# Graph attention on one core: carried sums, zeroed table and store queue replaced, gathers issued pair by pair

### Which function is being tuned?

```python
q = (x @ Wq + bq).reshape(N, H, D)
k = (x @ Wk + bk).reshape(N, H, D)
v = (x @ Wv + bv).reshape(N, H, D)
e = (edge_attr @ We).reshape(-1, H, D)
k_e = k[src] + e
v_e = v[src] + e
alpha = einsum('ehd,ehd->eh', q[dst], k_e) / sqrt(D)
a = exp(alpha - segment_max(alpha, dst)[dst])
out = segment_sum(a * v_e, dst) / segment_sum(a, dst)      # per node
x_r = x @ Wskip + bskip
beta = sigmoid(concat([out, x_r, out - x_r]) @ Wbeta)
out = beta * x_r + (1 - beta) * out
out = x + relu(layernorm(out) * ln_gamma + ln_beta)
result = layernorm(x + out)
```

### What was edited?

- The carry is gone: no shifted matmul, no `fade`, no `shift`. The first row of each group's sums goes to `first_tab`, the other 127 rows to the sums table, and a step behind the edge stage gathers the rows that groups share, adds the first rows, scaled, by 16 matmuls and scatters the result.
- The exponential of a pair uses the running maximum of four pairs earlier (`LAG = 4`), kept for each pair in `used_b`.
- The sums table is no longer zeroed in 11 transfers; two of its blocks are.
- The stores move from SP's queue to ACT's.
- The edge programs are written out for all 196 pairs in place of loops, and the order of the steps on each engine is another.
- POOL takes its indices from `src_all` directly, and waits for the landing of each pair's eight gathers.

```diff
-            def gather(q, par, reuse):
+            def gather(q):
+                par = q % 2
                 for u in range(2):
                     s = 2 * par + u
-                    if reuse:
+                    if q >= 2:
                         pool.wait_ge(kve_ok, 2 * q + u - 3)
-                    else:
-                        pool.wait_ge(idx_ok, q + 1)
-                    pool.sem_inc(slot_free, 1)
                     for t in range(TILES_G):
+                        tile = (2 * q + u) * TILES_G + t
                         pool.indirect_dma_start(
                             out=kv[:, s, t, :], out_offset=None, in_=kv_tab[:, :],
-                            in_offset=bass.IndirectOffsetOnAxis(
-                                ap=idx[:, par, u * TILES_G + t:u * TILES_G + t + 1], axis=0),
+                            in_offset=bass.IndirectOffsetOnAxis(ap=src_all[:, tile:tile + 1], axis=0),
                         ).then_inc(kv_ld[s], 16)
+                for u in range(2):
+                    pool.wait_ge(kv_ld[2 * par + u], 16 * TILES_G * (q // 2 + 1))
...
-                with pool.Fori(1, rounds) as i:
-                    for k in range(ROUND):
-                        gather(ROUND * i + k, k % 2, True)
+                for q in range(PAIRS):
+                    gather(q)
+                pool.wait_ge(sums_st, 16 * GROUPS)
+                for k in range(FK):
+                    pool.indirect_dma_start(out=base[:, k, :], ... in_=sum_tab[:, :], ...).then_inc(base_ld, 16)
+                pool.wait_ge(put_ok, 1)
+                pool.wait_ge(fix_ok, FK)
+                for k in range(FK):
+                    pool.indirect_dma_start(out=sum_tab[:, :], ... in_=base[:, k, :], ...).then_inc(fix_st, 16)

 # PE, one pair
-                    pe.matmul(sum_ps[u][:, 0:AC], hot_en[:, s, t, :], wv[:, s, t, :], start=(t == 0), stop=False)
-                pe.wait_ge(shift_ok, g + 1)
-                pe.wait_ge(sums_ok, g + 1)
-                pe.matmul(sum_ps[u][:, 0:AC], shift[:, u, :], sums[:, (s + 3) % 4, :],
-                          start=False, stop=True).then_inc(sum_ok, 1)
+                    mm = pe.matmul(sum_ps[u][:, 0:AC], hot_en[:, s, t, :], wv[:, s, t, :], start=(t == 0),
+                                   stop=(t == TILES_G - 1))
+                mm.then_inc(sum_ok, 1)
...
+            def step(q, par, i, sums=True, first_use=False, last=False, top=True, spread=True):
+                if sums:
+                    for u in range(2):
+                        node_sums(q - 1, 1 - par, u, first_use)
                 if not last:
+                    for u in range(2):
+                        edge_part(q + 1, 1 - par, u, i + par, False)
+                if top:
+                    top_row(q - 1, 1 - par)
+                if spread:
+                    max_spread(q - LAG + 1, 1 - par, q - LAG + 2)
                 if not last:
+                    for u in range(2):
+                        q_spread(q + 1, 1 - par, u, i + par, False)

 # ACT, one pair
+            def store(q, par, u, first_use=False):
+                g = 2 * q + u
+                w0 = act.value_load(dst_all[0:1, bass.ds(g * TILES_G, 1)], min_val=0, max_val=N_NODES)
+                act.wait_ge(sums_ok, g + 1)
+                if first_use and u == 0:
+                    act.wait_ge(zero_st, 32)
+                else:
+                    act.wait_ge(sums_st, 16 * g)
+                act.dma_start(later_rows[bass.ds(w0, P - 1), :], sums[1:P, 2 * par + u, :]).then_inc(sums_st, 16)
+                if u == 1:
+                    act.dma_start(first_tab[...], sums[0:1, 2 * par:2 * par + 2, :]).then_inc(rows_st[par], 16)
+
+            def step(q, par, i, first=None):
+                stores = first is None or first >= 2
+                if stores:
+                    for u in range(2):
+                        sums_out(q - 2, par, u, i - 1 if first is None else None)
+                if first is None:
+                    maximum_out(q - LAG, bass.ds(q, 1))
+                edge_distance(q, 0, first == 0)
+                edge_one_hot(q, par, 0, first is None or first >= 2)
+                edge_distance(q, 1, first == 0)
+                if stores:
+                    store(q - 2, par, 0, first == 2)
...
+                weights(q, par, q - LAG + 2 if first is None else 1, first is None or first >= 2)
+                edge_one_hot(q, par, 1, first is None or first >= 2)
+                if stores:
+                    store(q - 2, par, 1)

 # DVE, one pair
+            def step(q, par, i, first=None, ahead=True):
+                reuse = first is None or first >= 2
                 for u in range(2):
+                    keys_values(q, par, u, i, reuse)
+                for u in range(2):
+                    products(q, par, u, first == 0)
+                if first is None or first >= 3:
+                    pair_max(q - 2, par, q - 3 if first is None else None)
                 for u in range(2):
                     logits(q, par, u)
+                pair_top(q, par, reuse)
...
+                if ahead:
+                    for u in range(2):
+                        node_one_hot(q + 2, par, u, i + 1)
+                for u in range(2):
+                    weighted(q, par, u, reuse)
```

More of the change, by code:

```diff
@@ L43 @@
 PAIR = TILES_Q * P
+FP = PAIRS // 2
+FK = GROUPS // FP
+LAG = 4
 EPS = 1e-5
@@ L55, with build @@
 ZERO_W = BLOCKS * AC // ZERO_DMAS
-def build(nc, xT, x, eaT, srcT, dstT, dst, w, out):
+def build(nc, xT, x, eaT, srcT, dstT, dst, edgeT, w, out):
     ctx = ExitStack()
@@ L257, in build @@
         wv_ok = sem("wv_ok")
-        shift_ok = sem("shift_ok")
+        rows_st = [sem(f"rows_st{p}") for p in range(2)]
+        load_free = sem("load_free")
+        edge_ld = sem("edge_ld")
+        gap_ok = sem("gap_ok")
+        again_ok = sem("again_ok")
+        put_ok = sem("put_ok")
+        mask_ok = sem("mask_ok")
+        lower_ok = sem("lower_ok")
+        end_ok = sem("end_ok")
+        negs_ok = sem("negs_ok")
+        scales_ok = sem("scales_ok")
+        firsts_ld = sem("firsts_ld")
+        firsts_ok = sem("firsts_ok")
+        base_ld = sem("base_ld")
+        fix_mm = sem("fix_mm")
+        fix_ok = sem("fix_ok")
+        fix_st = sem("fix_st")
         sums_st = sem("sums_st")
@@ L387, in load, with load_row, load_queries @@
+            def load_row(q):
+                if q >= 2:
                     sp.wait_ge(hotne_ok, 2 * q - 2)
+                sp.dma_start(row_b[:, q % 2, :], rel_row[:, q * PAIR:(q + 1) * PAIR].to_broadcast([P, PAIR])
+                             ).then_inc(row_ld[q % 2], 16)
+            def load_queries(q):
+                nodes = [window(2 * q + u) for u in range(2)]
+                if q >= 2:
                     sp.wait_ge(q_ok, 2 * q - 2)
-                sp.dma_start(ea[:, par, :], eaT[:, bass.ds(q * PAIR, PAIR)]).then_inc(ea_ld[par], 16)
@@ L390, in load @@
-                sp.dma_start(row_b[:, par, :], rel_row[:, bass.ds(q * PAIR, PAIR)].to_broadcast([P, PAIR])
-                             ).then_inc(row_ld[par], 16)
+                    sp.sem_inc(load_free, 1)
                 for u in range(2):
[L393 to L401, removed]
-                    else:
[L403 to L407, removed]
@@ L409, in _ @@
-            with sp.If(grouped):
[L410 to L416, removed]
-                sp.wait_ge(zeros_ok, 1)
[L418 to L432, removed]
-                    for k in range(ROUND):
-                        load(ROUND * i + k, k % 2, True)
-                        store(ROUND * i + k - 3, (k + 1) % 2)
+                    sp.dma_start(q_win[:, 2 * (q % 2) + u, :], q_tab[bass.ds(nodes[u], P), :]
+                                 ).then_inc(qw_ld[q % 2], 16)
@@ new lines, in _ @@
+            with sp.If(grouped):
+                for q in range(2):
+                    load_edges(q)
+                    load_row(q)
+                    load_queries(q)
+                sp.wait_ge(zeros_ok, 1)
+                for row in (0, ROWS - P):
+                    sp.dma_start(sum_tab[row:row + P, :], zeros[:, 0:AC]).then_inc(zero_st, 16)
+                load_row(2)
+                for q in range(2, PAIRS):
+                    load_edges(q)
+                    load_queries(q)
+                    if q + 1 < PAIRS:
+                        load_row(q + 1)
@@ L436, in _ @@
                 first_x()
-                for q in range(PAIRS - 3, PAIRS):
-                    store(q, q % 2)
+                for p in range(2):
+                    sp.wait_ge(rows_st[p], 16 * (PAIRS // 2))
+                sp.dma_start(firsts[:, :, :], first_tab.rearrange("(p k) c -> p k c", k=FK)).then_inc(firsts_ld, 16)
                 sp.wait_ge(sums_st, 16 * GROUPS)
+                sp.wait_ge(fix_st, 16 * FK)
             with sp.Else():
@@ L537, in _ @@
             with pool.If(grouped):
[L538 to L541, removed]
-                with pool.Fori(1, rounds) as i:
```

(169 more changed lines are left out.)

180 lines of the change are left out of this document (71 added, 109 removed).

### What does the profiler show before the change?

How to read it: one execution, slowest core, us unless ns; L and a number is a source line. 1 busy time by engine, 2 the same in 40 slices (tenths; PEclk the granted TensorE clock), 3 DMA queues, 4 the chain that set the end, 5 groups by cost and what they waited for, 6 DMA issues and landing times.

```text
span 3084.3 us, 53847 instructions
## 1 busy us (share of the span) xinstructions
PE 2025.2 (66%) x11372; PEld 1839.3 (60%) x11372; DVE 1912.6 (62%) x4469; ACT 1037.9 (34%) x3208; POOL 1709.5 (55%) x1677
## 2 busy tenths in 40 slices
PE   7566666766666666666667666666666666666773
PEld 3365565666656656666666666665666666566542
DVE  6465666655656666565666565665665566656897
ACT  0133333333333333333333333333333333334354
POOL 0455555555555555555555555655555555554576
PEclk9777777777777777777777777777777777777555
DMA  8855555454545554545554555544454455545343
GB/s 275 291 163 152 149 154 159 144 154 143 151 148 148 155 157 143 157 144 150 153 157 145 158 149 151 159 144 148 150 152 149 147 153 147 154 147 152 106 123 88
DMA packets 319931, 475.78 MB, mean 154 GB/s; under 512 B 46812, under 2 KB 215900, under 8 KB 319806
## 3 DMA queue, kind: packets, MB, share of 16 engines
q1 hardware_dynamic: 244640, 269.88, 28.3%
q0 software_dynamic: 75264, 205.62, 22.8%
HBM read 414.83 MB, written 60.48 MB: 154 GB/s over the span
## 4 chain that ended last, share of the span: by engine, by line
another core or an unknown queue 37%; PE 20%; issue 14%; ACT 12%; DVE 11%; ACTq 2%; DMA 2%; SPq 1%; DVEq 1%; POOL 0%; POOLq 0%
ACT dist_en L794 7%; PE e_ps L671 6%; PE q_ps L684 4%; PE sum_ps L711 4%; ACT hot_en L803 2%; PE max_ps L698 2%; PE sum_ps L708 2%; DVE logit L1233 1%; ACT sums L832 1%; DVE n_bn L1258 1%; DVE logit L1250 1%; DMA xt_buf<-xT 1%; DVE logit L1027 1%; DVE hot_ne L1082 1%
## 5 line engine op out<-in xcount | busy, mean ns | idle before, releaser
L531 POOL DMA_INDIRECT kv<-kv_tab,idx x1568 | 1560.3, 995 | 1213.6 <-DVE kve L1008 736.1
L1008 DVE TENSOR_TENSOR kve<-kv,e_ps 128x1024 f32<-128x1024 f32 x392 | 478.8, 1221 | 596.5 <-remote 398.2
L711 PE MATMUL sum_ps<-sums,shift 128*128 128x136 f32 x784 | 216.9, 367 | 739.8 <-ACT sums L832 650.4
L832 ACT COPY sums<-sum_ps 128x136 f32<-128x136 f32 x392 | 106.9, 273 | 1562.6 <-remote 1254.2
L684 PE MATMUL q_ps<-q_win,hot_ne 128*128 128x128 f32 x3136 | 619.5, 377 | 0.6 <-issue 0.6
L711 PEld LDWEIGHTS sum_ps<-sums,shift 128*128 128x128 f32 x784 | 151.7, 240 | 769.2 <-issue 769.1
L684 PEld LDWEIGHTS q_ps<-q_win,hot_ne 128*128 128x128 f32 x3136 | 576.5, 284 | 4.0 <-issue 0.8
L671 PE MATMUL e_ps<-we,ea 128*128 128x128 f32 x3136 | 549.9, 334 | 10.3 <-DMA ea<-eaT 10.3
L671 PEld LDWEIGHTS e_ps<-we,ea 128*128 128x128 f32 x3136 | 517.2, 249 | 24.6 <-DMA ea<-eaT 10.9
L794 ACT ACTIVATE dist_en<-iota_n,neg_rel 128x128 bf16<-128x128 f32 x1568 | 497.5, 389 | 0.0
L708 PE MATMUL sum_ps<-wv,hot_en 128*128 128x136 f32 x3136 | 462.8, 294 | 36.7 <-issue 36.2
(11 more groups left out here) (98 smaller groups left out, 1334.5 us busy)
## 6 DMA issues: line engine op xcount, KB each, us to landing
ea<-eaT SPq DMA_DIRECT2D x196, 512.0 KB
row_b<-rel_row SPq DMA_DIRECT2D x196, 256.0 KB
sum_tab<-sums SPq DMA_DIRECT2D x392, 68.0 KB
kv<-kv_tab,idx POOLq DMA_INDIRECT x1568
q_win<-q_tab SPq DMA_DIRECT2D x392, 64.0 KB
kv_tab<-tab_buf SPq DMA_DIRECT2D x33, 384.0 KB, 3.1
sum_tab<-zeros SPq DMA_DIRECT2D x11, 612.0 KB
logit<-sum_tab SPq DMA_DIRECT2D x14, 476.0 KB, 5.6
```

The costliest lines, as they stand in the source:

```text
L531: pool.indirect_dma_start(out=kv[:, s, t, :], out_offset=None, in_=kv_tab[:, :], in_offset=bass.IndirectOffsetOnAxis(ap=idx[:, par, u * TI ...
L711: pe.matmul(sum_ps[u][:, 0:AC], shift[:, u, :], sums[:, (s + 3) % 4, :], start=False, stop=True).then_inc(sum_ok, 1)
L1008: dve.tensor_tensor(kve[:, s, :, :, :], kv[:, s, :, :].rearrange("p t (a c) -> p t a c", a=2), e4.to_broadcast([P, TILES_G, 2, C]), ALU.ad ...
```

### What were the times without the change?

| | |
|---|---|
| median of three runs | 3091.55 us |
| the profiled execution, its own time | 3086.13 us |
| its span | 3084.3 us |
| PE busy | 2025.2 us (66%) |
| PEld busy | 1839.3 us (60%) |
| DVE busy | 1912.6 us (62%) |
| ACT busy | 1037.9 us (34%) |
| POOL busy | 1709.5 us (55%) |
| granted PE clock, mean | 0.74 |
| indirect gathers | 1568, 205.62 MB on their queue |
| all DMA | 475.78 MB, mean 154 GB/s |

### What was expected?

The prediction took POOL's eight gathers (10.2 us) plus the last one's landing (2.6 us) as the bound, 12.8 us a pair. From 3091 us it took 215 and added 15 behind the stage: about 2890 us, range 2710 to 3080.

### Did it help?

Slower: a run takes 1.7% more time than it did.

The changed kernel took 3135.76 us (median of nine runs, 3128.97 to 3158.18) against 3085.59 us of the kernel before (ten runs): a ratio of 1.0172, 95% interval [1.0148, 1.0196]. It is slower. The profiled execution took 3150.36 us, its span is 3148.6 us.

A forecast was written before the change was run, and what follows sets the result against it.

The forecast's parts named there:

- POOL as the next limit: Edge stage, once the carry is gone: POOL's eight gathers, 10.2 us, and the last one's landing in series, 12.8 us a pair.
- The price of the landing wait: POOL's wait behind each pair's eighth gather: estimated at 2.6 us, from six stores chained by landing in 15.67 us.
- the 215 us that were to be saved: Edge stage: 1.1 us saved on each of 196 pairs, 215 us off the kernel's time.
- The carry as what held VectorE back: Edge stage: the second group's shifted matmul waits 3.3 us a pair for ScalarE's copy of the first group's sums.
- a release from outside: ScalarE's copy of the first group's sums, kernel before: it waits 6.7 us a pair for something outside the carry's round trip.
- ScalarE's stores as the way to slower: ScalarE's queue: stores and a landing wait ahead of the exponential, landing 4 us: 14.2 us a pair, 3150 us; slower 0.16.
- Behind the stage: The step after the edge stage, gathering and scattering in series: put at 15 to 20 us more.

### Why was the prediction wrong?

The prediction was 2890 us; the change measured 3135.76 us against 3085.59 us. The main cause: in the edge stage POOL issues eight gathers and then waits for their landing, one after the other, and this series takes 14.1 us a pair, a little more than the 13.9 us of the kernel before. Everything that the change saves lies on engines that now stand behind the gathers: VectorE idles 464 us of each 1000 before it takes up gathered data, 309 us of them for the gathers by the profile. A second such wait in each pair took the kernel to 3808.63 us, 3.4 us a pair more; without the wait it took 3013.19 us.

- **POOL as the next limit: right.** The prediction took POOL's gathers and the landing, in series, as the limit that comes next once the carry is gone (the round trip by which each group's sums took in those of the group before). In the changed kernel none of POOL's idle time is put down to another engine.
- **The price of the landing wait, the step that failed.** The prediction took 2.6 us for it, called an estimate, from six stores at the end of the edge stage that it read as landing one after another. That reading doesn't hold: at least two of those stores were waiting for their data, and a store isn't a gather. Measured, POOL stands still for 3.8 us behind the eighth gather: VectorE starts on the landing after 3.1 us, and POOL's next gather follows only 0.7 us later, a part that the sum had at nothing. By the trace's packet records the last data of the gather have been written 2.6 us behind its issue, so the figure met one part of the wait by luck. The whole pair was put at 12.8 us and measured 14.1 us: 1.2 us of the difference are the wait, the rest small changes in gathers and pauses. Over 196 pairs 1.3 us make 255 us, more than the 215 us that were to be saved.
- **What makes the landing long: in part open.** The feature loads are a small part (with an eighth of them a pair took 13.86 us), and it isn't the number of gathers (POOL stood still for 4.0 us behind four). The new stores have a share: with each store of 127 rows split into 112 and 15 the pair fell by 0.28 us.
- **The carry as what held VectorE back: not shown.** The prediction read the carry's waits as what set 13.9 us a pair. Without carry and without landing wait the pair still took 13.06 us, but with stores that are slower than before; no run took the carry out alone. The 6.7 us a pair that ScalarE's copy waited "for a release from outside" was counted as a cost of the carry. The profile doesn't say what released it; in the program the copy waits for TensorE's sums and for the landing of an earlier store.
- **ScalarE's stores as the way to slower: right time, other mechanism.** This rival put a landing of 4 us and ScalarE's waits together to 14.2 us a pair and 3150 us, with a chance of 0.16, and its time nearly came out. It is the landing in it that came out (3.8 us). ScalarE's order didn't hold the changed kernel: 542 of the 550 us that it idled before the exponential ended with VectorE. Without the landing wait the exponential does stand behind a store, for 94 us of 1000. What the stores cost the changed kernel is their shape. Without its first row a window is 127 rows, and such stores follow each other at 5.3 us where the split ones do at 2.1 to 2.4 us. With split stores the change took 3055.56 us, 1.2% less than the kernel before: the 80 us that the shape costs here are more than the 50 us by which the change loses.
- **Behind the stage** 15 to 20 us were put down; the traces show 27 us more, 16 of which go with the split stores.

The wait can't be called bad by itself. With 127-row stores taking it out saves about 120 us (3135.76 to 3013.19 us); with split stores taking it out costs about 80 us (3055.56 to 3136.12 us); put into the kernel before it saves 0.5% (3073.06 us). Nor is splitting the stores good by itself: without the wait it cost about 120 us (3013.19 to 3136.12 us). Without the wait and with split stores POOL mostly issues 16 gathers in a row, and TensorE's feature matmuls pause 261 us of 1000 without a visible wait; with whole stores most bursts are of eight, and these pauses come to 12 us. What the matmuls lack then isn't shown by the profile. The written-out programs fetch more instructions (2.49 MB on the two instruction queues, 0.27 MB before), and the looped kernel before shows no such pauses in its feature matmuls, but it hardly has bursts of more than eight gathers either; a kernel with loops and without the carry wasn't tried. This stays open.

### What carries over to other kernels?

Before you count a wait that you take off one engine as time saved, look whether the engine that feeds it is already near the same period; here gathers and landing took 14.1 us against 13.9 us, and no saving on the other engines could show. Price a landing wait from a transfer of the same kind under the same traffic, up to the point where the waiting engine works again, and look whether the row that you take it from holds other waits. When a change cuts a row off a 128-row transfer, measure the transfer again: splitting 127 into 112 and 15 rows was worth 80 us in this kernel. But measure the fix together with the waits around it: without the landing wait the same split cost 120 us.

### What did the runs show of the hardware that was not expected?

- A store of 127 rows of 544 bytes, from 127 partitions, follows the one before after 5.3 us where only these stores and the small ones of the first rows are under way; the same rows as 112 and 15 after 2.1 to 2.4 us. The Trainium skill, page "DMA: Bandwidth & Descriptors", section "Why a DMA increments its semaphore by 16 and not by 1", says that a DMA uses the largest number of DMA engines up to 16 that divides the slowest dimension of both its sides, and that 127 partitions therefore go to a single one. The trace agrees: of the packets on the queue of these stores never more than two are under way at once in the whole run, and the 128 packets of one store take 3.7 us; of a split store's 158 packets up to 20 are under way at once, and they take 0.7 to 1.0 us.
- Behind an indirect gather of 128 rows, issued as the last of eight, VectorE starts 3.1 us after the issue ends and POOL itself goes on after 3.8 us. The Trainium skill, page "DMA: Bandwidth & Descriptors", section "Anatomy of one DMA — SWDGE (gpsimd) path", fits 2.0 us plus bytes at 436 GB/s, which would be 2.3 us for its 128 KB, an estimate by that page. The trace has more, under the traffic of the edge stage, and the measurement decides.
- Where POOL issues 16 gathers in a row, TensorE pauses in the middle of a group: single matmuls stand 1.05 to 2.53 us apart without a visible wait. With bursts of 16 as the rule this came to 261 us of 1000. That the bursts cause it is suggested by their coincidence alone.
